# First layer normalisation of an attention and gated feed-forward block: half of the squares on VectorE, warming products regrouped

## The chip, the cores and the metric

The kernel is one program on the 8 cores of a Trainium2 chip. Each core has its own TensorE (PE), VectorE (DVE), ScalarE (ACT), GpSimd (POOL) and SyncE (SP), and the cores do not exchange data. The time is the device time of the slowest core in microseconds. Before the change it is 345.2 us, the median of three runs (344.5 to 346.25).

## The reference, cut to what matters

x is (2, 2048, 256). The block is an attention of 16 heads of 16 features whose scores are a covariance plus a product of variances, then a normalisation, then a gated feed-forward part and a second normalisation:

```python
def _layernorm(x, axis=-1, eps=1e-05):
    m = jnp.mean(x, axis=axis, keepdims=True)
    v = jnp.var(x, axis=axis, keepdims=True)
    return (x - m) / jnp.sqrt(v + eps)

x = _layernorm(x + attention(x, Wq, Wk, Wv, Wo))      # the first normalisation
h = silu(tlin(x, w1)) * tlin(x, w2)                   # 256 -> 1024
h = gelu(tlin(h, h1))                                 # 1024 -> 1024
h = gelu(tlin(h, h2))
x = _layernorm(x + tlin(h, w3))                       # 1024 -> 256
```

The feed-forward weights are ternary with one scale for each output.

## The kernel before, in words

Each core owns 512 queries of one batch row and computes keys and values of its whole row of 2048. The queries stand in four tiles of 128 rows (QT = 4), each 256 features wide. After the features of Q and K, the attention runs to about 240 us: TensorE makes scores in two layouts, VectorE takes maxima, ScalarE exponentials, TensorE the sums over keys.

What follows is the stretch that the change is about. TensorE turns the second half of the heads (L938), ScalarE and VectorE copy the turned heads, and TensorE projects with wo (L944, eight records behind the last copy). VectorE adds the residual tile by tile with a row sum (L757) and makes the negated mean of each (L744). In the first normalisation ScalarE squares each tile with its mean as bias and a row sum (`deviation`, L596), two tiles and then one square root for both (L599). VectorE takes the reciprocal of the deviation of one tile (`norm`, L748) and writes x1 of that tile (L750), four times. Behind its last square root ScalarE loads the table of Silu (L605).

TensorE in this stretch: behind the last projection stand 12 products of a constant tile (`keep_warm`, L801, `WARM_NORM[0]`), bf16, 128 by 128 by 256, whose result nobody reads. Then its stream waits for a flag, loads it into a register (L1040), waits for all 22 pieces of the feed-forward weights (L423), and branches (`pe.If`, L1096) into one of two copies of the feed-forward code: one for weights with bits below the short format, one without; these inputs take the second. That copy begins with the turns of x1: for each tile a wait for that tile of x1, two transposes into the two halves of x1T in PSUM (L1058), and 4, 3, 1 and 5 warming products behind tiles 0 to 3. ScalarE copies both halves of x1T to SBUF as the high part (L608), VectorE makes the low part (L766), and TensorE starts with eight products at L1067 and then all others at L1052. The order is written by hand; each engine runs its stream in order, and semaphores join them.

Of the kernel before, what the change touches and what calls it, by code (L numbers as in the profile page):

```python
# [20 lines left out]
F32 = mybir.dt.float32  # L21
# [4 lines left out]
ALU = mybir.AluOpType  # L26
ACT = mybir.ActivationFunctionType
# [3 lines left out]
P = 128  # L31
# [7 lines left out]
E, F = 256, 1024  # L39
# [3 lines left out]
QT = NQ // P  # L43
# [110 lines left out]
           [ITEM_AT[x] for x in (("F", 6), ("F", 7), ("F", 8), ("F", 9), ("var", "K1"))]]  # L154
SQ = 4
STAGE = 4
WARM_NORM = (12, 4, 3, 1, 5)
FRING = 4
RAW = 4
CHECK = 1024  # L160
# [6 lines left out]
def build_layer(nc, t):  # L167
    with ExitStack() as ctx:
        place_at = [-(-nc.sbuf_base // 64) * 64]

        def at(name, shape, dt, offset):
            return nc.alloc_sbuf_tensor_at(name, shape, dt, offset=offset)

        def size(shape, dt):
            n = 2 if dt == BF16 else 4
            for x in shape[1:]:
                n *= x
            return -(-n // 64) * 64

        def sb(name, shape, dt):  # L180
            offset = place_at[0]
            place_at[0] += size(shape, dt)
            return at(name, shape, dt, offset)

        def sem(name):
            return ctx.enter_context(nc.semaphore(name))
# [5 lines left out]
        scale = sb("scale", [P, 4, FC], F32)  # L192
        s3_row = sb("s3_row", [P, E], F32)
        eps = sb("eps", [P, 1], F32)
# [9 lines left out]
        neg_mean = sb("neg_mean", [P, 2, QT], F32)  # L204
        sq_sum = sb("sq_sum", [P, 2, QT], F32)
        std = sb("std", [P, 2, QT], F32)
        rstd = sb("rstd", [P, 2, QT], F32)
        junk = sb("junk", [P, E], F32)
# [32 lines left out]

        merge_at = place_at[0]
        heads = sb("heads", [P, QT, E], F32)
        headsT = sb("headsT", [P, EC, BANK], F32)
        res = sb("res", [P, QT, E], F32)
        low_sums = at("low_sums", [P, CHECK // 2], F32, place_at[0] - QT * E * 4)
# [6 lines left out]
        x1 = at("x1", [P, QT, E], F32, hid1_at + 2 * FC * BANK * 4)  # L253
# [19 lines left out]
        ring = [ps_row[:, i * BANK:(i + 1) * BANK] for i in range(FRING)]  # L273
# [27 lines left out]
        col_ready, exp_done, pv_done, sum_copied = sem("col_ready"), sem("exp_done"), sem("pv_done"), sem("sum_copied")  # L301
        turned, den_made, heads_made = sem("turned"), sem("den_made"), sem("heads_made")
        headsT_in_psum, headsT_made, second_half, projected = sem("headsT_in_psum"), sem("headsT_made"), sem("second_half"), sem("projected")
        res_made, mean_made, squared, std_made, rstd_made = (
            sem("res_made"), sem("mean_made"), sem("squared"), sem("std_made"), sem("rstd_made"))
        x1_made, x1T_in_psum, x1T_hi, x1T_lo = sem("x1_made"), sem("x1T_in_psum"), sem("x1T_hi"), sem("x1T_lo")
        w_landed = [sem(f"w_landed{m}") for m in range(len(chunks))]
        low_seen, looked_at, worst_made, worst_landed, flag_set = sem("low_seen"), sem("looked_at"), sem("worst_made"), sem("worst_landed"), sem("flag_set")
# [195 lines left out]
        def _(act):  # L504
# [85 lines left out]
            def deviation(n, first, count):  # L590

                for j in range(first, first + count):
                    act.wait_ge(mean_made, n * QT + j + 1)
                    if j > first:
                        act.wait_ge(squared, n * QT + j)
                    nc.scalar.activation(junk[:, :], res[:, j, :], ACT.Square, bias=neg_mean[:, n, j:j + 1],  # L596
                                         accum_out=sq_sum[:, n, j:j + 1]).then_inc(squared, 1)
                act.wait_ge(squared, n * QT + first + count)
                nc.scalar.activation(std[:, n, first:first + count], sq_sum[:, n, first:first + count], ACT.Sqrt, scale=1.0 / E,  # L599
                                     bias=eps[:, :]).then_inc(std_made, count)  # L600

            for j in range(0, QT, 2):
                deviation(0, j, 2)
            act.wait_ge(late_landed, 5 * DMA)
            nc.scalar.activation(spare[:, :], eps[:, :], ACT.Silu)  # L605
            for c in range(EC):
# [25 lines left out]
            for j in range(QT):  # L632
                deviation(1, j, 1)

        @block.vector
        def _(dve):
            nc.vector.memset(warm[:, :], 1.0).then_inc(warm_set, 1)

            for w in range(2):
                dve.wait_ge(wk_landed if w else wq_landed, DMA)  # L640
                for tile in range(2):
                    n = 2 * w + tile
# [99 lines left out]
            def mean(n, j):  # L742
                dve.wait_ge(res_made, n * QT + j + 1)
                nc.vector.tensor_scalar(neg_mean[:, n, j:j + 1], total[:, n, j:j + 1], -1.0 / E, None, ALU.mult).then_inc(mean_made, 1)  # L744

            def norm(n, j, dst, done):
                dve.wait_ge(std_made, n * QT + j + 1)
                nc.vector.reciprocal(rstd[:, n, j:j + 1], std[:, n, j:j + 1]).then_inc(rstd_made, 1)  # L748
                dve.wait_ge(rstd_made, n * QT + j + 1)
                nc.vector.tensor_scalar(dst[:, j, :], res[:, j, :], neg_mean[:, n, j:j + 1], rstd[:, n, j:j + 1],  # L750
                                        ALU.add, ALU.mult).then_inc(done, 1)

            for j in range(QT):
                dve.wait_ge(projected, j + 1)
                if j == 0:
                    dve.wait_ge(late_landed, 5 * DMA)
                nc.vector.scalar_tensor_tensor(res[:, j, :], wide[j], 1.0, xres[:, j, :], ALU.mult, ALU.add,  # L757
                                               accum_out=total[:, 0, j:j + 1]).then_inc(res_made, 1)
                if j >= 1:
                    mean(0, j - 1)  # L760
            mean(0, QT - 1)
            for j in range(QT):
                norm(0, j, x1, x1_made)
            for c in range(EC):
                dve.wait_ge(x1T_hi, c + 1)
                nc.vector.tensor_tensor(x1T[:, 1, c, :], x1_t[c], x1T[:, 0, c, :].bitcast(F32), ALU.subtract).then_inc(x1T_lo, 1)  # L766
# [18 lines left out]
            for j in range(QT):  # L785
# [4 lines left out]
                                               accum_out=total[:, 1, j:j + 1]).then_inc(res_made, 1)  # L790
# [6 lines left out]
        def _(pe):  # L797
            def keep_warm(n, bank):

                for _ in range(n):  # L800
                    nc.tensor.matmul(bank[:, 0:E], warm[:, 0:P], warm[:, :], start=True, stop=True)  # L801
# [140 lines left out]
            def project(c, j):  # L942

                ins = nc.tensor.matmul(wide[j], headsT[:, c, j * P:(j + 1) * P], wo[:, c, :], start=(c == 0), stop=(c == EC - 1))  # L944
                if c == EC - 1:
                    ins.then_inc(projected, 1)
# [83 lines left out]
            for j in range(QT):  # L1030
# [4 lines left out]
                project(1, j)  # L1035
            keep_warm(WARM_NORM[0], ring[0])

# [4 lines left out]
            def ffn(whole):  # L1042

                def part(x):
                    return x.bitcast(F32) if whole else x

                def product(dst, chunks, pair, ready, first_ready):
                    for c in range(chunks):
                        if first_ready:
                            pe.wait_ge(ready, c + 1)  # L1050
                        for r in range(2):
                            ins = nc.tensor.matmul(dst, *pair(c, r), start=(c == 0 and r == 0), stop=(c == chunks - 1 and r == 1))  # L1052
                    return ins

                for j in range(QT):
                    pe.wait_ge(x1_made, j + 1)
                    for c in range(EC):
                        ins = nc.tensor.transpose(x1_t[c][:, j * P:(j + 1) * P], x1[:, j, c * P:(c + 1) * P], ident[:, :])  # L1058
                        if j == QT - 1:
                            ins.then_inc(x1T_in_psum, 1)  # L1060
                    keep_warm(WARM_NORM[j + 1], ring[0])

                for r in range(2):
                    for c in range(EC):
                        pe.wait_ge(x1T_lo if r else x1T_hi, c + 1)
                        for i in range(2):
                            ins = nc.tensor.matmul(ring[i], part(weights[i][:, c, 0:P]), part(x1T[:, r, c, :]),  # L1067
                                                   start=(c == 0 and r == 0), stop=(c == EC - 1 and r == 1))
                            if c == EC - 1 and r == 1:
                                ins.then_inc(up_made, 1)  # L1070
                for o in range(1, FC):
                    for i in range(2):
                        if 2 * o + i >= FRING:
                            pe.wait_ge(raw_made if i else gate_made, o - 1)
                        product(ring[(2 * o + i) % FRING], EC,
                                lambda c, r: (part(weights[i][:, c, o * P:(o + 1) * P]), part(x1T[:, r, c, :])),
                                None, False).then_inc(up_made, 1)
                for i in range(2):
                    for o in range(FC):
                        if o >= FRING:  # L1080
                            pe.wait_ge(layer_hi[i], o - FRING + 1)
                        elif i == 1:
                            pe.wait_ge(layer_hi[0], FC - FRING + o + 1)
                        else:
                            pe.wait_ge(raw_made if o % 2 else gate_made, FC - 1 + o // 2)
                        product(ring[o % FRING], FC,
                                lambda c, r: (part(weights[2 + i][:, c, o * P:(o + 1) * P]), part(hid[i][:, r, c, :])),
                                layer_lo[0] if i else lo1_made, o == 0).then_inc(layer_made[i], 1)
                for j in range(QT):
                    product(wide[j], FC,  # L1090
                            lambda c, r: (part(hid[0][:, r, c, j * P:(j + 1) * P]), part(weights[4][:, c, :])),
                            layer_lo[1], j == 0).then_inc(down_made, 1)
# [60 lines left out]
```

## Time and profile before

| | us |
|---|---|
| median of the runs | 345.2 (344.5 to 346.25) |
| the profiled execution | 347.33 |
| its slowest core, first to last instruction (core 1) | 345.5 |
| its fastest core (core 6) | 339.2 |
| TensorE busy on core 1 | 318.1 |
| VectorE busy | 224.8 |
| ScalarE busy | 218.1 |
| GpSimd busy | 92.9 |

The profiled execution is one run among several; 1.8 us of its time lie outside the span of the slowest core. PE, DVE, ACT and POOL name the engines; PEld is the weight load of TensorE, PEldq its sequencer's own instructions. A granted clock of 1.00 is TensorE's 2.4 GHz, 0.50 its 1.2 GHz. L12 is line 12 of the kernel before.

### The profile page before, as it was taken

The page shows a single profiled execution, that of the slowest core. Times are in us where ns is not written, and L with a number is a line of the kernel's source. Part 1 is how long each engine was busy: PE and PEld are TensorE (multiplying, and loading weights), DVE is VectorE, ACT ScalarE, POOL GpSimd, SP SyncE. Part 2 cuts the span into 40 slices and gives each one's busy share as a digit, 9 for nine tenths or more (in the row PEclk, how much of TensorE's full clock was granted, in tenths as well). Part 3 has the DMA queues.
Part 4 walks back from the last instruction along what each step waited for, and adds up shares of the span by engine and source line. Part 5 has one row for each costly group of instructions (what it writes and reads, how often), then busy time and mean ns, then how long its engine had stood idle before and what let it go on. Part 6 is the DMA issues. An engine that isn't in the chain of part 4 may idle for free.

```text
span 345.5 us, 9122 instructions; the slowest of 8 cores (339.2 to 345.5 us)
## 1 busy us (share of the span) xinstructions
PE 318.1 (92%) x3957; PEld 190.9 (55%) x3957; DVE 224.8 (65%) x303; ACT 218.1 (63%) x405; POOL 92.9 (27%) x126
## 2 busy tenths in 40 slices
PE   2997998899989899999999999999879999999994
PEld 0345354344445445454554555745568888888884
DVE  3564888988898888888988898922426612112125
ACT  1575223777878787888888888999536643233253
POOL 4117438465345225443254333000000000000000
PEclk9999999999999999999999999999969999999999
DMA  7556273873640772606322140000000000000001
GB/s 187 188 189 165 73 261 90 200 226 106 160 155 2 203 222 76 233 9 197 117 69 76 46 124 2 4 4 2 4 2 2 1 0 2 0 0 0 3 0 61
DMA packets 14729, 29.90 MB, mean 87 GB/s; under 512 B 2819, under 2 KB 8531, under 8 KB 14687
## 3 DMA queue, kind: packets, MB, share of 16 engines
q1 hardware_dynamic: 10431, 16.61, 15.6%
q0 software_dynamic: 4256, 12.67, 13.4%
q8 instruction: 33, 0.54, 0.6%
q14 instruction: 9, 0.07, 0.1%
HBM read 24.32 MB, written 4.95 MB: 85 GB/s over the span
## 4 chain that ended last, share of the span: by engine, by line
PE 76%; DVE 8%; ACT 8%; DMA 4%; issue 3%; SPq 1%; ACTq 0%
PE ps_row L1052 21%; PE ps_sum L911 15%; PE ps_row L859 14%; PE ps_col L898 13%; DVE part_max L674 5%; ACT probs L576 4%; PE ps_col L810 3%; PE ps_col L835 2%; PE ps_col L884 2%; DMA x_in<-in_x_keys 2%; PE ps_col L1052 2%; DMA K<-k_rows 2%; DVE rest L659 1%; DMA q_rows<-stage 1%; ACT junk L596 1%
## 5 line engine op out<-in xcount | busy, mean ns | idle before, releaser
L674 DVE TENSOR_REDUCE part_max<-ps_row 128x2 f32<-128x1024 f32 x128 | 151.8, 1220 | 19.8 <-PE ps_row L859 17.3
L576 ACT ACTIVATE probs<-ps_col 128x512 f32<-128x512 f32 x256 | 136.8, 598 | 25.6 <-PE ps_col L898 23.3
L859 PE MATMUL ps_row<-K,Q 108*32 108x512 bf16 x1024 | 83.8, 380 | 6.3 <-DVE part_max L674 4.1
L898 PE MATMUL ps_col<-Q,K 108*32 108x512 bf16 x1024 | 88.6, 380 | 0.7 <-ACT probs L576 0.6
L911 PE MATMUL ps_sum<-probs,V 128*17 128x256 f32 (+1 forms) x928 | 83.5, 402 | 4.6 <-ACT probs L576 4.5
L1052 PE MATMUL ps_row<-hid,weights 128*128 128x512 f32 x256 | 59.9, 395 | 0.0
L1052 PEld LDWEIGHTS ps_row<-hid,weights 128*128 128x128 f32 x256 | 48.1, 188 | 11.6
L859 PEld LDWEIGHTS ps_row<-K,Q 108*32 108x32 bf16 x1024 | 32.6, 109 | 38.3 <-DVE part_max L674 11.4
L898 PEld LDWEIGHTS ps_col<-Q,K 108*32 108x32 bf16 x1024 | 32.1, 96 | 32.0 <-ACT probs L576 11.8
L770 DVE TENSOR_TENSOR hid<-raw,hid 128x512 fp32r<-128x512 f32 x24 | 16.5, 689 | 48.5 <-ACT hid L630 48.4
L911 PEld LDWEIGHTS ps_sum<-probs,V 128*17 128x17 f32 x928 | 28.8, 98 | 25.1 <-ACT acc L535 7.2
L438 POOL CAST low_bits<-weights 128x512 f32<-128x512 uint16 x28 | 17.1, 610 | 81.3 <-DVE part_max L674 38.1
L440 POOL TENSOR_TENSOR low_sums<-low_sums,low_bits 128x512 f32<-128x512 f32 x28 | 35.8, 1277 | 2.3
L629 ACT ACTIVATE raw<-ps_row,scale 128x512 f32<-128x512 f32 x16 | 11.1, 691 | 38.0 <-PE ps_row L1052 38.0
L810 PE MATMUL ps_col<-x_in,w_c 128*128 128x512 f32 x28 | 16.2, 720 | 6.9 <-DMA x_in<-in_x_keys 6.9
L344 POOL DMA_DIRECT2D Q<-q_rows x24 | 13.7, 722 | 15.0 <-DMA q_rows<-stage 15.0
L513 ACT ACTIVATE sq<-ps_col 128x512 f32<-128x512 f32 x7 | 4.2, 598 | 20.1 <-PE ps_col L810 19.9
L835 PE MATMUL ps_col<-w_in,x_in 128*128 128x256 f32 x64 | 15.7, 389 | 0.0
L835 PEld LDWEIGHTS ps_col<-w_in,x_in 128*128 128x128 f32 x64 | 11.7, 190 | 6.0 <-issue 4.7
L810 PEld LDWEIGHTS ps_col<-x_in,w_c 128*128 128x128 f32 x28 | 6.1, 230 | 14.3 <-issue 13.7
L1052 PE MATMUL ps_row<-x1T,weights 128*128 128x512 f32 x56 | 13.2, 396 | 0.0
L1052 PEld LDWEIGHTS ps_row<-x1T,weights 128*128 128x128 f32 x56 | 10.5, 188 | 2.5
(105 smaller groups left out, 248.7 us busy)
## 6 DMA issues: line engine op xcount, KB each, us to landing
weights<-in_ffn_h POOLq DMA_DIRECT2D x16, 512.0 KB, 5.1
K<-k_rows SPq DMA_DIRECT2D x15, 216.0 KB
k_rows<-stage SPq DMA_DIRECT2D x8, 384.0 KB, 5.7
weights<-in_ffn_w POOLq DMA_DIRECT2D x6, 512.0 KB, 8.0
K<-k_rows SPq DMA_DIRECT2D x15, 144.0 KB
x_in<-in_x_keys SPq DMA_DIRECT2D x4, 512.0 KB, 7.7
K<-k_rows SPq DMA_DIRECT2D x17, 72.0 KB
q_rows<-stage SPq DMA_DIRECT2D x2, 384.0 KB, 3.2
```

The costliest lines, as they stand in the source:

```text
L344: eng.dma_start(dst[BLOCKS[b]:BLOCKS[b + 1], cols], own[:, parts, cols]).then_inc(landed, DMA)
L438: nc.gpsimd.tensor_copy(low_bits[:, :], chunk_view(m)[:, part].bitcast(U16)[:, ::2]).then_inc(low_seen, 1)
L440: nc.gpsimd.tensor_tensor(low_sums[:, :], low_sums[:, :], low_bits[:, :], ALU.add).then_inc(low_seen, 1)
L576: nc.scalar.activation(probs[g % 2][:, e, :], ps_col[RING_AT[("col", k)] % CRING][:, :], ACT.Exp).then_inc(exp_done, 1)
L674: nc.vector.reduce_max(dst, src, AX_X).then_inc(row_free, 1)
L770: nc.vector.tensor_tensor(dst[:, 1, o, :], raw[o % RAW][:, :], dst[:, 0, o, :].bitcast(F32), ALU.subtract).then_inc(lo_done, 1)
L810: ins = nc.tensor.matmul(piece_bank[("F", f)][:, :], w_c[w][:, kc, tile * P:(tile + 1) * P], x_in[:, c, kc, :], start=(kc == 0), stop=(kc ...
L835: ins = nc.tensor.matmul(piece_bank[("V", v)][:, j * E:(j + 1) * E], x_in[:, c, kc, first + j * P:first + (j + 1) * P], w_in[2][:, kc, :], ...
L859: ins = nc.tensor.matmul(ps_row[quarter:quarter + 32, at:at + BANK], Q[p % SLOTS][side][0:ROWS, queries], K[p % SLOTS][side][0:ROWS, c * B ...
L898: ins = nc.tensor.matmul(ps_col[at % CRING][quarter:quarter + 32, :], K[p % SLOTS][side][0:ROWS, tt * P + quarter:tt * P + quarter + 32], ...
L911: ins = nc.tensor.matmul(ps_sum[32 * e:32 * e + VD, queries], V[:, tt, 2 * (g // 8) + side, :], probs[g % 2][:, e, queries], start=(g == f ...
L1052: ins = nc.tensor.matmul(dst, *pair(c, r), start=(c == 0 and r == 0), stop=(c == chunks - 1 and r == 1))
```

## The change

Tiles 1 and 3 are squared on VectorE: (res - mean) times res with a row sum, behind all four means. ScalarE squares tiles 0 and 2 only, and then makes the two square roots, each for two tiles. VectorE takes one reciprocal for two tiles. `WARM_NORM` becomes (24, 7): 24 warming products behind the projection and ahead of the flag, none between the turns, 7 behind the last turn. The second normalisation keeps its form; only its semaphore counts change.

```diff
-WARM_NORM = (12, 4, 3, 1, 5)
+WARM_NORM = (24, 7)
...
+        junk_odd = at("junk_odd", [P, E], F32, merge_at)
...
                     if j > first:
-                        act.wait_ge(squared, n * QT + j)
+                        act.wait_ge(squared, QT // 2 + j)
...
-                act.wait_ge(squared, n * QT + first + count)
+                act.wait_ge(squared, QT // 2 + first + count)
...
             for j in range(0, QT, 2):
-                deviation(0, j, 2)
+                act.wait_ge(mean_made, j + 1)
+                nc.scalar.activation(junk[:, :], res[:, j, :], ACT.Square, bias=neg_mean[:, 0, j:j + 1],
+                                     accum_out=sq_sum[:, 0, j:j + 1]).then_inc(squared, 1)
+                act.wait_ge(squared, j // 2 + 1)
+            for j in range(0, QT, 2):
+                act.wait_ge(squared_odd, j // 2 + 1)
+                nc.scalar.activation(std[:, 0, j:j + 2], sq_sum[:, 0, j:j + 2], ACT.Sqrt, scale=1.0 / E, bias=eps[:, :]).then_inc(std_made, 2)
...
             mean(0, QT - 1)
-            for j in range(QT):
-                norm(0, j, x1, x1_made)
+            for j in range(1, QT, 2):
+                dve.wait_ge(mean_made, j + 1)
+                nc.vector.scalar_tensor_tensor(junk_odd[:, :], res[:, j, :], neg_mean[:, 0, j:j + 1], res[:, j, :], ALU.add, ALU.mult,
+                                               accum_out=sq_sum[:, 0, j:j + 1]).then_inc(squared_odd, 1)
+                dve.wait_ge(squared_odd, j // 2 + 1)
+            for j in range(0, QT, 2):
+                dve.wait_ge(std_made, j + 2)
+                nc.vector.reciprocal(rstd[:, 0, j:j + 2], std[:, 0, j:j + 2]).then_inc(rstd_made, 2)
+                dve.wait_ge(rstd_made, j + 2)
+                for i in (j, j + 1):
+                    nc.vector.tensor_scalar(x1[:, i, :], res[:, i, :], neg_mean[:, 0, i:i + 1], rstd[:, 0, i:i + 1],
+                                            ALU.add, ALU.mult).then_inc(x1_made, 1)
...
                         if j == QT - 1:
                             ins.then_inc(x1T_in_psum, 1)
-                    keep_warm(WARM_NORM[j + 1], ring[0])
+                keep_warm(WARM_NORM[1], ring[0])
```

## Rows read from the trace of the kernel before

**Rows 1.** The cores, of them core 4: span, mean granted clock.
```profile
core 4: 345.1 us, clock 0.981
```

**Rows 2.** The chain that ended last, core 1: start us, us, what.
```profile
252.27 0.36 issue
...
259.81 72.81 PE ps_row L1052 x312
```

**Rows 3.** Timeline of PE, core 1: start us, us, what, [idle before it].
```profile
246.13 0.70 PE L944 MATMUL ps_sum<-wo,headsT 128*128 128x256 f32 x2 [0.47 <-ACT headsT L588]
246.67 1.46 PE L944 MATMUL ps_col<-wo,headsT 128*128 128x256 f32 x6
247.96 1.47 PE L801 MATMUL ps_row<-warm 128*128 128x256 bf16 x12
252.63 0.69 PE L1058 MATMUL ps_row<-ident,x 128*128 128x128 f32 x2 [3.19 <-DVE x L750]
...
259.65 6.70 PE L1052 MATMUL ps_row<-x1T,weights 128*128 128x512 f32 x28
```

**Rows 4.** Timeline of DVE and ACT, core 1, first normalisation.
```profile
247.84 0.51 ACT L596 ACTIVATE junk<-res,neg_mean 128x256 f32<-128x256 f32 x1 [1.75 <-DVE neg_mean L744]
...
249.75 0.41 DVE L750 TENSOR_SCALAR x<-res,neg_mean,rstd 128x256 f32<-128x256 f32 x1
```

**Rows 5.** Lines 1040 and 1096, core 1: duration ns min/median/max, start us.
```profile
L1040 PEldq TENSOR_LOAD <-flag x1: 489/489/489, 246.7 to 246.7; - x1
...
L1096 PEldq COMPARE_BRANCH  x1: 3763/3763/3763, 248.8 to 248.8; - x1
```

**Rows 6.** Line 1096, core 4.
```profile
L1096 PEldq COMPARE_BRANCH  x1: 3320/3320/3320, 249.7 to 249.7; - x1
```

**Rows 7.** 244 to 260 us, cores 1, 4, 5: busy PE, PEld, DVE, ACT, POOL, granted clock.
```profile
244.00:260.00 16.00, 12.33 (x67) 9.79 (x66) 6.44 (x28) 6.96 (x18) 0.00 (x0) 0.79 0.01 3
...
244.00:260.00 16.00, 12.77 (x97) 9.87 (x96) 6.74 (x29) 8.18 (x19) 0.00 (x0) 0.89 0.01 3
...
244.00:260.00 16.00, 12.65 (x73) 10.05 (x72) 8.02 (x27) 8.91 (x20) 0.00 (x0) 1.00 0.01 3
```

**Rows 8.** Timeline of PE, core 5.
```profile
251.29 0.44 PE L1058 MATMUL ps_row<-ident,x 128*128 128x128 f32 x2 [2.84 <-DVE x L750]
251.56 0.60 PE L801 MATMUL ps_row<-warm 128*128 128x256 bf16 x4
252.00 0.38 PE L1058 MATMUL ps_row<-ident,x 128*128 128x128 f32 x2
...
252.87 0.38 PE L1058 MATMUL ps_row<-ident,x 128*128 128x128 f32 x2
...
253.83 2.16 PE L1067 MATMUL ps_row<-x1T,weights 128*128 128x512 f32 x8
255.83 8.56 PE L1052 MATMUL ps_row<-x1T,weights 128*128 128x512 f32 x36
```

**Rows 9.** Timeline of PE, core 4.
```profile
253.12 0.45 PE L1058 MATMUL ps_row<-ident,x 128*128 128x128 f32 x2 [2.75 <-DVE x L750]
...
259.02 5.29 PE L1052 MATMUL ps_row<-x1T,weights 128*128 128x512 f32 x22
```

**Rows 10.** Timeline of DVE, core 1, second normalisation.
```profile
341.13 0.42 DVE L789 SCALAR_TENSOR_TENSOR res<-y,x 128x256 f32<-128x256 f32 x1
```

**Rows 11.** Timeline of ACT, core 5.
```profile
253.18 1.09 ACT L608 ACTIVATE x1T<-ps_row 128x512 fp32r<-128x512 f32 x2 [1.56 <-PE ps_row L1058]
```

**Rows 12.** Timeline of PE early in the kernel, core 4 and then core 1.
```profile
33.34 1.06 PE L859 MATMUL ps_row<-K,Q 108*32 108x512 bf16 x16 [1.90 <-DMA K<-k_rows]
...
34.50 1.06 PE L859 MATMUL ps_row<-K,Q 108*32 108x512 bf16 x16 [1.99 <-DMA K<-k_rows]
```

**Rows 13.** 34 to 36 us, core 4 and then core 1; columns as in rows 7.
```profile
34.00:36.00 2.00, 2.00 (x11) 0.88 (x4) 1.98 (x2) 0.00 (x0) 1.15 (x1) 0.74 0.06 15
...
34.00:36.00 2.00, 1.50 (x17) 0.77 (x18) 1.18 (x2) 0.00 (x0) 1.49 (x2) 1.00 0.31 105
```

More of the change, by code:

```diff
@@ L303, in build_layer @@
         headsT_in_psum, headsT_made, second_half, projected = sem("headsT_in_psum"), sem("headsT_made"), sem("second_half"), sem("projected")
-        res_made, mean_made, squared, std_made, rstd_made = (
-            sem("res_made"), sem("mean_made"), sem("squared"), sem("std_made"), sem("rstd_made"))
+        res_made, mean_made, squared, squared_odd, std_made, rstd_made = (
+            sem("res_made"), sem("mean_made"), sem("squared"), sem("squared_odd"), sem("std_made"), sem("rstd_made"))
         x1_made, x1T_in_psum, x1T_hi, x1T_lo = sem("x1_made"), sem("x1T_in_psum"), sem("x1T_hi"), sem("x1T_lo")
```

## Prediction, made before the changed kernel was run

> **What bounds the kernel now.** I read the cores first: core 1 ends last at 345.5 us, with core 4 only 0.4 us ahead of it [rows 1], so the change is worth what it is worth on these two. Next comes the chain that ended last: from the first normalisation it runs ScalarE, VectorE, then TensorE for the whole feed-forward part, whose products are 72.81 us without a break [rows 2]. Whatever brings their first product forward brings the end forward by as much. The question is therefore only when L1052 starts.
>
> The chain says that TensorE's turns of x1 waited for VectorE's last x1 tile, 0.36 us before [rows 2]. That name is wrong. The first turn needs only the first x1 tile, written by 249.75 + 0.41 = 250.16, and starts at 252.63, 2.5 us later [rows 3, 4]. Between the warming products and the turns TensorE's own instruction stream has a load of the flag into a register (L1040), the waits for the weights, and the branch of the `If` (L1096). The rows of these two lines show the load at 246.7 and the branch from 248.8 for 3.763 us, so until 252.56; the first turn follows 0.07 us later [rows 3, 5]. On core 4 the branch takes 3.32 us, from 249.7 to 253.0, and the turn starts at 253.12 [rows 6, 9]. **The branch is the gate**; the x1 tiles lie ready behind it.
>
> Two more things in these rows carry the forecast. The load runs at 246.7, when the array is at the third of the 8 records of L944 and has not begun the warming products (247.96) [rows 3, 5]. So the sequencer runs ahead of the array: by 5 products and 12 warming products, each with its weight load, that is 34 instructions. And while the branch lasts the array runs dry: the warming products of core 1 end at 249.44, then 3.19 us idle [rows 3]. Over the 16 us around that idle time the granted clock is 0.79 on core 1, 0.89 on core 4 and 1.00 on core 5, which was idle for 2.84 us [rows 7, 8]: between the two levels, 1.2 and 2.4 GHz, 0.89 is 0.11 x 16 / 0.5 = 3.5 us at the lower one, 0.79 is 6.7 us. The other five cores, which rows 7 leave out, read 0.89 too, so seven of eight fell. What that costs: from first turn to first L1052, core 5 needs 255.83 - 251.29 = 4.54 us, core 4 5.90, core 1 7.02 [rows 3, 8, 9].
>
> **The change part by part.**
>
> Squares, statistics and reciprocals. Now x1 tile 3 is ready at 252.27 [rows 2]. After: two squares on VectorE at about 0.5 us each (the nearest row is the residual sum of the last stage, same form, both inputs in SBUF, 0.42 [rows 10]; the reading of its sum comes on top), starting behind the last mean at 248.8, so to 249.8. ScalarE squares tiles 0 and 2 meanwhile (about 0.7 each, 247.84 to 249.3 [rows 4]), two square roots follow the odd squares and end at about 250.15. VectorE then has one reciprocal and two x1 tiles twice, 0.82 per pair: tile 0 at 250.45 (0.3 later than now), tile 3 at 251.6 (0.65 earlier). Value on the path: **nothing**, from both sides, because the turns start after 252.5 in either version and the last of them 0.7 later. It would count only if the branch ended over 2 us earlier. The ScalarE table load for Silu, which sits behind the square roots, moves 0.65 earlier with them; nobody waits for it.
>
> The warming products ahead of the branch, 12 to 24. On the array they add 12 x 0.107 = 1.28 us (core 5: 4 take 0.44 net, 251.56 to 252.00 [rows 8]), so they end at 250.72 on core 1. They stand ahead of the load and the branch in the stream, so what counts is what they cost the sequencer. It was released with the array at 246.13 (both wait there for headsT), and had issued 16 instructions of L944 and 24 of the warming at 246.7: 40 in 0.57 us, 14 ns each [rows 3, 5]. Twenty-four more: 24 x 0.014 = 0.34 us. That holds if the sequencer may stand that far ahead; the load would then run at 247.0, with the array near its fourth record of L944, so about 56 instructions ahead. The rows show 34. Bounds: 0.2 us (part of the 0.57 is not issue) and, if 34 is the limit, the load waits until 17 of the 24 warming products are left, 247.96 + 7 x 0.107 = 248.7, 2.0 us later than now. I take 0.3: nothing in the rows says that 34 is a limit, it is what had been issued when the load came. The branch itself I leave at its 3.3 to 3.8.
>
> The Trainium skill, page "Advanced Engine Details and Errata", section "Engine Queue Depths", gives TensorE a queue of 64 instructions on trn2; the 16 + 48 instructions fit in it exactly, and by it the delay is the 0.3, not 2.0. The same page, section "Control Flow Timing", gives a compare-and-branch as about 108 ns, where the rows here have 3763 ns: by the page's price the turns would wait for x1 and the change would gain what its last tile gains, 0.65. The measurement decides, and that case is out.
>
> The 4 + 3 + 1 products between the turns go. At full clock they cost 8 x 0.107 = 0.86 us between the first and the last turn, at the low clock 8 x 0.213 = 1.70 (core 5 starts turn 4 1.58 after turn 1 [rows 8]). Cover: none, all lie on the path.
>
> The 5 products behind the turns become 7. At full clock L1067 waits for ScalarE's first copy of x1T anyway: on core 5 the copy starts 0.31 after the last turn starts and is done at 253.75, L1067 starts 253.83 [rows 8, 11]; 7 products end at about 253.84 in its time. Cost 0.0 to 0.02. At the low clock the two cost up to 0.43.
>
> **Sum at full clock**: turn 1 +0.3 later; from turn 1 to L1052 4.54 - 0.86 + 0.02 = 3.70. If the clock stays: core 4 gains 5.90 - 3.70 - 0.3 = **1.9 us**, core 1 gains 7.02 - 3.70 - 0.3 = 3.0. In the profiled execution core 4 would then end last at 345.1 - 1.9 = 343.2, against its span of 345.5 and a time of 347.33 with the 1.8 us around it, so 345.0. That execution is 2.1 above the median of the runs, in part through core 1's long stretch at the low clock. On the median I count core 4's gain, the common one: 345.2 - 1.9 = **343.3**.
>
> **Does the clock stay?** The idle time falls from 2.72 to 3.19 us to: branch end +0.3, warming end +1.28, so 1.75 to 2.2 us. Nearest rows: with 2.7 to 3.2 idle it fell on 7 of 8 cores. Early in the kernel core 4 was idle for 1.90 us and its clock then fell (0.74 from 34 to 36 us); core 1 was idle for 1.99 and kept 1.00 [rows 12, 13]. So it is near even, and leans to kept because the work on both sides is denser here.
>
> **Rivals.**
>
> The clock still falls. Core 4's 3.5 us at the lower level cost it 5.90 - 4.54 = 1.36; now turns, warming and L1067 follow each other without a gap, and such a stretch costs up to half of itself, so 1.36 to 1.75, about 1.5. Turn 1 to L1052 is then 5.2, and the gain 5.90 - 5.2 - 0.3 = 0.4: 344.8. For it: the early core 4 row. Against: core 5, which kept the clock at 2.84.
>
> The warming pushes the branch (the other side, slower). If the sequencer may be no further ahead than the rows' 34 instructions, the load comes 2.0 later, the idle grows from 3.2 to 3.9 us, the clock falls as now, and only the 8 products come back, 0.9 to 1.1 net of the two added: 345.2 + 2.0 - 1.0 = 346.2. It decides from the point where 12 more products delay the load by more than what leaves the turns, about 0.9 us. If the load were tied to the array's last product in full, the push would be 1.28 and the result 345.6; but the load is shown ahead of the first. A second stretch at the low clock, as on core 1 (1.1 more), would give 347.3.
>
> The change does less than it says: the normalisation part is worth nothing, as said, in all cases; if the clock had stayed in both versions only 0.86 - 0.3 = 0.5 would be left: 344.7. It falls in with the first rival's range.
>
> **How the numbers follow.** Clock kept 0.5: 343.3, own range 342.4 to 344.0 (issue 0.2 to 0.5, core 1's larger gain, spread of the runs 344.5 to 346.25). Clock falls on a core that ends last, or only 0.5 us is left, 0.35: 344.8 (344.2 to 345.3). Pushed 0.12: 346.2, of it 0.04 above 346.9. Something larger to the good 0.03. The range takes the first two cases and the near end of the third: 342.4 to 345.7. Within 0.5%, about what a measurement of this kernel can tell from no change, is 343.5 to 346.9; the likeliest case lies on that border, so a little over half of it and the last counts as faster: 0.36; slower 0.06; the rest 0.58.
>
> **What would show it.** In the profile after: the load of L1040 0.85 us behind the first L944 record in place of 0.57 (right), or inside the warming products (pushed). The branch again 3.3 to 3.8, its end 0.1 ahead of the first turn, x1 tile 3 ready before that. Idle before the first turn 1.75 to 2.2. Turn 1 to L1052 about 3.7 with the granted clock at 1.00, over 5 with it at 0.5. Wrong would be: a turn that starts right at the end of an x1 tile, a branch of a different length (the code behind it has moved), or a stretch of low clock that comes elsewhere, as at the end of the kernel.

## The result, and the profile after

The kernel after the change takes 347.15 us against 345.14 us for the kernel before, both medians of 20 runs on the same chip: a ratio of 1.0049, 95% interval 1.003 to 1.0069. It is slower by 0.5%, where 343.3 us was forecast with a range up to 345.7. Two runs before and three after, in which cores ran disturbed at a lower clock and took 365 us and more, are left out of the ratio: it compares the means of the others, 345.2 and 346.9 us.

In the text, times written as S + t are counted from S, the start of the first record of the second half of the projection (L961 after, L944 before), since the cores reach it at different times; the rows show the profile's own times. On core 3, which ended last, the timeline of PE after the change reads (start, us, what, idle before):

```profile
244.82 0.70 PE L961 MATMUL ps_sum<-wo,headsT 128*128 128x256 f32 x2 [0.47 <-ACT headsT L589]
245.35 1.46 PE L961 MATMUL ps_col<-wo,headsT 128*128 128x256 f32 x6
246.65 2.78 PE L818 MATMUL ps_row<-warm 128*128 128x256 bf16 x24
253.32 1.97 PE L1075 MATMUL ps_row<-ident,x 128*128 128x128 f32 x8 [3.89 <-issue]
255.08 1.70 PE L818 MATMUL ps_row<-warm 128*128 128x256 bf16 x7
256.43 3.30 PE L1084 MATMUL ps_row<-x1T,weights 128*128 128x512 f32 x8
259.57 1.79 PE L1069 MATMUL ps_row<-x1T,weights 128*128 128x512 f32 x7
```

These answer to [rows 3]. The first turn is at S + 8.50; on core 1 before it was at S + 6.50. The idle time ahead of it is 3.89 us where 1.75 to 2.2 was forecast. The rows of the load and of the branch on the same core (line, operation, duration in ns, start) answer to [rows 5]:

```profile
L1057 PEldq TENSOR_LOAD <-flag x1: 487/487/487, 247.3 to 247.3; - x1
...
L1113 PEldq COMPARE_BRANCH  x1: 3911/3911/3911, 249.4 to 249.4; - x1
```

The load starts 2.5 us behind S, in the middle of the warming products, where it had started 0.6 behind S. On every core it is the same: S + 2.51 after, S + 0.56 before (the rows round starts to a tenth; the differences here are taken from the trace's own starts). VectorE's part, the same core:

```profile
247.39 0.48 DVE L771 SCALAR_TENSOR_TENSOR junk_odd<-res,neg_mean 128x256 f32<-128x256 f32 x1
...
247.91 0.48 DVE L771 SCALAR_TENSOR_TENSOR junk_odd<-res,neg_mean 128x256 f32<-128x256 f32 x1
...
248.75 0.73 DVE L779 TENSOR_SCALAR x<-res,neg_mean,rstd 128x256 f32<-128x256 f32 x2
...
249.60 0.73 DVE L779 TENSOR_SCALAR x<-res,neg_mean,rstd 128x256 f32<-128x256 f32 x2
```

The last x1 tile is ready at 250.33, S + 5.51, 0.6 us earlier than before (S + 6.12), and then lies there for 3 us. In the chain of waits of this core the step in front of the turns now carries no engine's name; it is time in which the profile counts nothing:

```profile
249.60 0.74 DVE x L779 x2
250.34 2.98 issue
253.32 1.97 PE ps_row L1075 x8
```

The granted clock over the 16 us around the gap, cores 3 and 5, answers to [rows 7]:

```profile
244.00:260.00 16.00, 11.64 (x61) 9.41 (x59) 6.23 (x25) 5.21 (x12) 0.00 (x0) 0.79 0.01 2
...
244.00:260.00 16.00, 12.02 (x103) 9.48 (x103) 7.28 (x31) 7.16 (x15) 0.00 (x0) 1.00 0.01 3
```

Three cores (1, 4, 5) kept the full clock; two (0, 7) spent 3.4 us at the 1.2 GHz level, three (2, 3, 6) 6.8 us. In means over the eight cores, read from each core's timeline:

| mean of 8 cores, us | before | after |
|---|---|---|
| load of the flag, from S | 0.56 | 2.51 |
| branch starts | 2.68 | 4.53 |
| branch lasts | 3.47 (3.29 to 3.76) | 3.61 (3.31 to 3.96) |
| first turn | 6.21 | 8.20 |
| first turn to first product of the main loop | 5.88 | 5.00 |
| the same on cores at full clock | 4.54 | 3.66 |
| first product of the main loop, from S | 12.09 | 13.20 |
| from there to the end | 86.04 | 86.03 |

So the change put 1.99 us in front of the first turn and took 0.88 out behind it: 1.1 us later in the mean. The time moved by 1.7 us by the ratio (1.0 to 2.4 by its interval). The slowest core sets it, and in this profile of the kernel before one core of eight had the long stretch at the low clock, in this one after three have, and one of them ended last. Over all runs in the ratio, 3.3 of the eight cores had a mean granted clock under 0.99 after the change, and in 16 of the 17 the core that ended last was one of them; for the kernel before, in 33 runs timed on another chip beside the first experiments, it was 1.1 of eight, and 17 of 33. A mean does not say where in the kernel the clock was low, so that this makes up the rest of the 1.7 us is likely and not shown.

### The profile page after: what moved, and what is told of

It is laid out like the page before. It is cut to its first block, busy times and chain, and to the rows that moved or that the text cites. A ratio compares the mean times of both kernels' runs of the same rounds, so it can differ in the third digit from the quotient of the medians.

```text
span 345.7 us, 9134 instructions; the slowest of 8 cores (339.5 to 345.7 us)
## 1 busy us (share of the span) xinstructions
PE 318.3 (92%) x3963; PEld 191.4 (55%) x3963; DVE 224.7 (65%) x305; ACT 217.1 (63%) x401; POOL 92.9 (27%) x126
## 4 chain that ended last, share of the span: by engine, by line
PE 79%; DVE 7%; ACT 6%; issue 3%; DMA 3%; SPq 1%; ACTq 0%; DVEq 0%
PE ps_row L1069 21%; PE ps_sum L928 16%; PE ps_row L876 14%; PE ps_col L915 13%; DVE part_max L681 4%; ACT probs L577 4%; PE ps_col L827 4%; PE ps_col L852 2%; DMA x_in<-in_x_keys 2%; PE ps_col L901 2%; PE ps_col L1069 2%; PE ps_row L827 2%; DMA K<-k_rows 1%; PE ps_row L1084 1%; PE ps_row L947 1%
```

## The experiments

Each kernel is timed beside the kernel before on the same chip. "First product" is the first product of the feed-forward main loop, counted from S, mean of the eight cores.

### e1: 12 products ahead again

```diff
-WARM_NORM = (24, 7)
+WARM_NORM = (12, 7)
```

> The changed kernel with 12 warming products ahead of the flag in place of 24; the VectorE squares, the pairwise reciprocals, and 7 products behind the turns stay. Measured from the first record of the second half of the projection (S). Theory, the sequencer can be only some 34 instructions ahead of the array: the load of the flag is back at S + 0.56 (it was at S + 2.51 with 24), the first turn at S + 6.2, idle before it about 3.0, turns to first L1069 product 3.66 at full clock and about 5.2 with one stretch at the low clock; time 0.8 us under the kernel before, ratio 0.9975. Rival, the VectorE squares or the regrouping behind the branch make the loss: load at S + 0.56, but the time stays at or over that of the kernel before, ratio 1.002 to 1.005.

Measured: ratio 0.9969 (0.9945 to 0.9993). The load is back at S + 0.56 on all cores, the first turn at S + 6.38, first product at S + 11.54. Core 1:

```profile
242.91 0.70 PE L961 MATMUL ps_sum<-wo,headsT 128*128 128x256 f32 x2 [0.47 <-ACT headsT L589]
...
249.53 1.57 PE L1075 MATMUL ps_row<-ident,x 128*128 128x128 f32 x8 [3.32 <-issue]
...
254.72 7.63 PE L1069 MATMUL ps_row<-x1T,weights 128*128 128x512 f32 x32
```

From the turns to the main loop it takes 5.19 us on this core, as forecast for one stretch at the low clock; all eight cores had one. With one number set back the loss has turned into a gain, so neither the squares on VectorE nor the regrouping behind the branch made it.

### e2: the old normalisation with the new warming products

```diff
-WARM_NORM = (12, 4, 3, 1, 5)
+WARM_NORM = (24, 0, 0, 0, 7)
```

(against the kernel before)

> The kernel before with its own normalisation, and only the warming products changed as in the change: 24 ahead, none between the turns, 7 behind. Theory, the normalisation is worth nothing because x1 lies ready long before the branch ends: load at S + 2.5, first turn at S + 8.2, last x1 tile at S + 6.1, ratio to the kernel before as the whole change, 1.005. Rival, the VectorE squares cost: ratio under 1.000.

Measured: ratio 1.003 (1.0007 to 1.0054). Load at S + 2.51, first turn at S + 8.23, last x1 tile at S + 6.12, first product at S + 13.13, against 13.20 with the whole change. The slower sign is there without the new normalisation. The ratio is somewhat under that of the whole change, but the two intervals overlap and the stretch in the trace agrees to 0.07 us: the normalisation counts for nothing that shows here.

### e3: 6 products ahead

```diff
-WARM_NORM = (24, 7)
+WARM_NORM = (6, 7)
```

> The changed kernel with 6 products ahead. Queue theory: 16 + 12 = 28 instructions lie between S and the load, fewer than 34, so nothing holds the load and it starts at S or before, up to 0.6 us earlier than S; first turn at S + 5.2 to 5.8. Rival, the sequencer is held at the wait of the projection and then pays 14 ns for each instruction: load at S + 0.4, first turn at S + 6.0. In both the warming ends at S + 2.5 and TensorE idles about 3 us; time 0.5 to 1 us under that of 12 ahead by the first theory, 0.2 by the second, if the clock falls alike.

Measured: ratio 0.9947 (0.992 to 0.9975). The load starts at S + 0.09, the first turn at S + 5.79, first product at S + 10.97, 0.57 before e1, with one stretch at the low clock on all eight cores as there. Neither forecast of the load hit: it is later than "at S or before" and earlier than the 0.4 of a price for each instruction. The first turn fell into the range of the first (5.2 to 5.8). Twenty-eight instructions lie between S and the load, and the load comes less than 0.1 us behind S. So my 14 ns for each instruction was wrong as well: the 0.56 us before the change had not been issue time. What the load waited for at S is the point when headsT arrives, for which the first of those instructions waits; in e4, with 16 in between, the load is at S + 0.05 on every core.

### e5: 18 products ahead

```diff
-WARM_NORM = (24, 7)
+WARM_NORM = (18, 7)
```

> The changed kernel with 18 warming products ahead of the flag. From the runs with 6, 12 and 24 (load at S + 0.09, 0.56 and 2.51, S being the first record of the second half of the projection) the theory is that the load starts when some 33 instructions are left in front of it on the array: with 18 that is one product into the warming, 0.64 us before the point with 24, so S + 1.87; branch at S + 3.9, first turn at S + 7.3 to 7.9. Rival, a fixed price for each product ahead (0.16 us for each, the mean of the three): load at S + 1.5.

Measured in a single run, which says nothing about the time: load at S + 1.85 on all eight cores (1.87 forecast, 1.5 by the rival). Core 0, whose S is 244.95:

```profile
L1057 PEldq TENSOR_LOAD <-flag x1: 490/490/490, 246.8 to 246.8; - x1
```

Now these points tell how far the sequencer may be ahead. The 8 records of the projection take the array to S + 1.83, and each warming product 0.109 more. With 24 ahead the load comes at S + 2.51, 0.68 behind the first of them, when 7 have started and 17 have not. With 18 it comes at S + 1.85, when the first has started and 17 have not. With 12 it comes at S + 0.56, in the third record of the projection, when 5 of these and 12 of the others, again 17, have not started. **The load starts when 17 products are left in front of it that have not started**, and not before headsT is there (6 ahead, 13 left). By the trace's own starts it comes 0.02 us behind the start of a product on every core of every kernel with 12, 18 or 24 ahead of the load, and the weight load of the first of the 17 has then begun too: 33 instructions are left, where the prediction counted 34. As every product here has its weight load, the runs do not tell a limit in products from one in instructions.

The Trainium skill, page "Advanced Engine Details and Errata", section "Engine Queue Depths", gives TensorE 64 entries. By it the load would have come at once with 18 ahead (52 instructions) and with 24 (64). In the runs the load comes only when 33 are left, and the measurement decides.

### e10: 24 products ahead and nothing else

```diff
-WARM_NORM = (12, 4, 3, 1, 5)
+WARM_NORM = (24, 4, 3, 1, 5)
```

(against the kernel before)

> The kernel before with one number changed: 24 products ahead in place of 12; 4, 3, 1 and 5 behind the turns and the old normalisation stay. Theory, this is the loss by itself: load at S + 2.51, first turn at S + 8.2, then 4.54 at full clock or 5.9 with one stretch at the low clock to the first L1052 product, 2 us behind the kernel before; ratio 1.006, over the whole change's 1.0049 by about the 0.9 us that the products between the turns cost. Rival, the loss of the change is in the missing products between the turns: ratio 1.000 to 1.002.

Measured: ratio 1.0055 (1.0032 to 1.0078); load at S + 2.51, first turn at S + 8.14, first product at S + 13.77, 1.7 us behind the kernel before. From turn to main loop it is 4.54 on the three cores at full clock, as before the change. This one number is enough to make the loss.

### e4: load and waits ahead of the warming products

```diff
-            keep_warm(WARM_NORM[0], ring[0])
             pe.wait_ge(flag_set, 1)
             some = pe.value_load(flag[0:1, 0:1], min_val=0, max_val=LOW_HALF * CHECK)
...
             for m in range(len(chunks)):
                 chunk_landed(pe, m)
+            keep_warm(WARM_NORM[0], ring[0])
             with pe.If(some != 0):
```

> The changed kernel with the wait for the flag, its load and the waits for the weights moved ahead of the 24 warming products, so that only the branch stands behind them. Theory, the queue holds whatever stands behind the warming products: the load and the waits (about 2.1 us of sequencer time) then run while the array works on the projection, the branch starts at S + 2.8 to 3.2 instead of S + 4.53, first turn at S + 6.3 to 6.8, warming ends near S + 4.9, idle 1.5 to 1.9 us and the clock stays at full on most cores; turn to first L1069 product 3.66; ratio about 0.994. Rival, the load waits until the array has finished all in front of it, or the idle time is not what drops the clock: first turn at S + 8, or the low clock as before, ratio 0.998 to 1.005.

Measured: ratio 0.9943 (0.9913 to 0.9973). Core 1:

```profile
L1054 PEldq TENSOR_LOAD <-flag x1: 494/494/494, 244.3 to 244.3; - x1
```

```profile
244.28 0.70 PE L961 MATMUL ps_sum<-wo,headsT 128*128 128x256 f32 x2 [0.47 <-ACT headsT L589]
...
246.41 2.78 PE L818 MATMUL ps_row<-warm 128*128 128x256 bf16 x24
250.92 1.09 PE L1072 MATMUL ps_row<-ident,x 128*128 128x128 f32 x8 [1.73 <-issue]
251.85 0.93 PE L818 MATMUL ps_row<-warm 128*128 128x256 bf16 x7
...
254.58 7.63 PE L1066 MATMUL ps_row<-x1T,weights 128*128 128x512 f32 x32
```

The same 24 products, but the load at S + 0.05, the branch at S + 2.79, the first turn at S + 6.39. The clock stayed at full on all eight cores, the turns reach the main loop in 3.66, and the first product is at S + 10.06, 2.0 us ahead of the kernel before. This is nearly the profile that the prediction had described for the change itself. The branch too shows the limit: it starts 0.68 us into the warming products, with 17 of 24 not started, on all eight cores.

### e6: the same with 12

```diff
-WARM_NORM = (24, 7)
+WARM_NORM = (12, 7)
```

(against e4)

> The kernel of e4 (load and waits ahead of the warming products, only the branch behind them) with 12 warming products in place of 24. The branch starts when load and waits are through and 12 products are issued, S + 2.4; first turn at S + 5.9 to 6.4; the warming starts behind the waits, at about S + 2.1, and ends at S + 3.5, so TensorE idles 2.4 to 2.9 us. Theory, the clock falls with the length of the idle time (it stayed on 8 of 8 cores at 1.4 to 2.0 us, fell on 8 of 8 at 2.9 to 3.5): it falls on some of the cores, and turns to first L1066 product is 3.66 on the others, 5.2 on these; ratio 0.994 to 0.998. Rival, what keeps the clock is the number of warming products, not the gap: it falls on all cores.

Measured: ratio 0.9919 (0.989 to 0.9947), better than the 0.994 to 0.998 of the forecast, from e4 not to be told apart. Branch at S + 2.26, first turn at S + 5.94, first product at S + 9.98. The clock fell on two of eight cores. Core 2, which kept it, and then core 1, which didn't:

```profile
249.82 1.09 PE L1072 MATMUL ps_row<-ident,x 128*128 128x128 f32 x8 [2.05 <-DVE x L779]
```

```profile
249.60 1.73 PE L1072 MATMUL ps_row<-ident,x 128*128 128x128 f32 x8 [2.58 <-DVE x L779]
```

By the timelines' own idle figure, which is 0.17 us less than the one I used in the expectations because it ends with the modelled tail of the last product, the clock fell on 0 of 8 cores at 1.3 to 1.8 us idle (e4), 2 of 8 at 2.05 to 2.6, and 8 of 8 at 2.7 to 3.3 (e1). With 12 warming products it was kept on six cores here and on none in e1, so their number by itself is not what keeps it.

### e7: without TensorE's waits for the weights

```diff
-            for m in range(len(chunks)):
-                chunk_landed(pe, m)
             keep_warm(WARM_NORM[0], ring[0])
             with pe.If(some != 0):
```

(against e6; the flag is made only after all pieces have landed, so its wait covers them)

> The kernel of e6 without TensorE's 22 waits for the weights. They are implied: the flag is made after VectorE and GpSimd have waited for all pieces, so its wait stands for them. Theory, the branch is the gate and everything in front of it counts: branch at S + 1.3, first turn possible at S + 4.6 to 5.2; now x1 is near: its first tile is ready at S + 4.3, its last at S + 5.5, so the last turn starts at S + 5.6 to 5.9 and the first L1066 product at S + 8.5 to 8.9 (12.1 in the kernel before), idle under 2 us and full clock; ratio 0.990. Rival, the branch fetch is not what the turns wait for: no more than 1.1 us gained over e4, or the first turn stays at S + 6.

Measured: ratio 0.9895 (0.9864 to 0.9926). Core 3:

```profile
244.22 0.70 PE L961 MATMUL ps_sum<-wo,headsT 128*128 128x256 f32 x2 [0.47 <-ACT headsT L589]
...
248.74 1.49 PE L1072 MATMUL ps_row<-ident,x 128*128 128x128 f32 x8 [1.22 <-DVE x L779]
250.06 0.93 PE L818 MATMUL ps_row<-warm 128*128 128x256 bf16 x7
250.80 2.16 PE L1081 MATMUL ps_row<-x1T,weights 128*128 128x512 f32 x8
252.80 9.49 PE L1066 MATMUL ps_row<-x1T,weights 128*128 128x512 f32 x40
```

The branch starts at S + 0.99 and ends between S + 4.4 and 4.9, by core. But the first product is at S + 8.57 to 8.59 on all eight: the spread of the branch is gone, because the last x1 tile (S + 5.51) has become the bound. The clock stayed at full on all eight. The branch came earlier than the S + 1.3 of the forecast; the rest fell into its ranges but for the first turn, on some cores up to 0.13 us early.

### e8: the same with the old normalisation

```diff
-            for j in range(1, QT, 2):
...
-            for j in range(0, QT, 2):
...
+            for j in range(QT):
+                norm(0, j, x1, x1_made)
```

(against e7; ScalarE's two calls of `deviation` come back as well)

> The kernel of e7 with the normalisation of the kernel before (all squares on ScalarE, a reciprocal for each tile). Theory, here the normalisation is on the path: last x1 tile at S + 6.1, last turn S + 6.2, first product of the feed-forward loop at S + 9.15, 0.3 to 0.6 us behind e7; ratio 0.9915. Rival, the normalisation counts in neither: equal to e7 within 0.1 us in the traces.

Measured: ratio 0.9918 (0.9891 to 0.9945). The last x1 tile is at S + 6.12. Core 6 kept the clock and has its first product at S + 9.17, 0.59 behind e7, as forecast. The other seven are at S + 10.6 to 10.7, which was not forecast: their clock fell. Cores 6 and 0:

```profile
247.56 0.66 PE L1055 MATMUL ps_row<-ident,x 128*128 128x128 f32 x4 [1.17 <-DVE x L750]
248.74 0.96 PE L1055 MATMUL ps_row<-ident,x 128*128 128x128 f32 x4 [0.53 <-DVE x L750]
```

```profile
247.52 0.66 PE L1055 MATMUL ps_row<-ident,x 128*128 128x128 f32 x4 [1.26 <-DVE x L750]
248.61 1.01 PE L1055 MATMUL ps_row<-ident,x 128*128 128x128 f32 x4 [0.44 <-DVE x L750]
```

The gap ahead of the first turn is as short as in e7 (1.2 to 1.8 us), but on these two cores a second one stands between the turns of tiles 1 and 2, which wait for x1. The two differ by little and fell on different sides; why so much as seven of eight fell, these rows do not tell.

### e9: the same with products between the turns

```diff
-WARM_NORM = (12, 7)
+WARM_NORM = (12, 4, 3, 1, 5)
```

(against e8; the products stand behind each turn again)

> The kernel of e8 (load first, no waits for the weights, 12 ahead, old normalisation) with the old products behind the turns, 4, 3, 1 and 5, in place of 7 behind the last. In e8 the turns wait for x1 and the clock fell on 7 of 8 cores although TensorE idled only 1.4 to 1.9 us before the first turn. Theory, where the turns wait for x1 the products between them are free and keep the clock: the 4 and the 3 fit into the 1.6 us between x1 tile 1 and tile 2, the 1 costs 0.1 at most, last turn S + 6.2 to 6.4, first product of the feed-forward loop at S + 9.1 to 9.4 with full clock on most cores, against 10.68 in e8 on the cores whose clock fell; ratio 0.989 to 0.990. Rival, the clock falls with the idle time ahead of the first turn, whatever stands between the turns: S + 10.7 again, ratio 0.992.

Measured: ratio 0.9893 (0.9854 to 0.9932). No core lost the clock in this stretch; first product at S + 9.18 to 9.48. Core 1:

```profile
249.29 0.44 PE L1055 MATMUL ps_row<-ident,x 128*128 128x128 f32 x2 [1.64 <-DVE x L750]
249.56 0.60 PE L801 MATMUL ps_row<-warm 128*128 128x256 bf16 x4
...
251.83 2.15 PE L1064 MATMUL ps_row<-x1T,weights 128*128 128x512 f32 x8
```

Where the turns wait for x1, the products between them cost up to 0.3 us and save the clock of seven cores in these two profiles. All runs that count in the ratios agree: a mean granted clock over 0.994 was held by 2.2 of eight cores in e8 and by 7.5 of eight in e9. The ratios of the two, 0.9918 and 0.9893, have intervals that overlap, so that the time gained by it is read from the traces alone. Where the turns do not wait, as in the kernel that the change was made on, the products cost 0.88.

## Why the prediction was wrong

**The step that failed** is "Twenty-four more: 24 x 0.014 = 0.34 us ... I take 0.3: nothing in the rows says that 34 is a limit, it is what had been issued when the load came." It was the limit, but for one instruction (33). The prediction had counted the 34 instructions, had the price if they were a limit (2.0 us) and gave it 0.12. The term that it put at 0.3 us measured 1.95: the load came that much later with 24 ahead (after the change, e2 and e10) and back at its old place with 12 (e1); branch and first turn followed, 1.85 and 1.99 later. The 14 ns for an instruction, from the same two rows, were the wait for the limit divided by the instructions; e3 shows the load less than 0.1 us behind S with 28 in between. A single row where the sequencer is N ahead cannot tell "N is all it may" from "N is what it had time for"; taking the second, against a bound that the text itself worked out, was the mistake.

**The clock.** "Does the clock stay?" hung on the idle time shrinking to 1.75 to 2.2 us; it grew to 3.3 to 3.9. Near the forecast idle time the clock did stay: on 8 of 8 cores in e4, at 1.3 to 1.8 us, mostly below the forecast, and on the four cores of e6 between 2.0 and 2.4, so the near even chance leaned too little to kept. At 3.3 to 3.9 it is mixed in the profile after: kept on three cores, fallen for 3.4 us on two and for 6.8 on three. In both profiles the stretches add up to 27 us over the eight cores.

**The branch is the gate**: right. The turns start less than 0.1 us after its end in both kernels, and e7 shows what comes when it goes earlier. "The branch of a different length": it did not move beyond its spread by core, 3.29 to 3.97 us over all runs.

**The normalisation is worth nothing on the path**: right for this kernel (e2 has the loss without it, e1 the gain with it). Its own price was right as well: last tile 0.61 earlier (0.65 forecast), odd squares 0.48 and 0.09 for the reading of the sum (0.5). Behind an earlier branch it is worth 0.6 us (e7 against core 6 of e8).

**The products between the turns**: 0.86 forecast, 0.88 measured (4.54 to 3.66 at full clock), and the 7 behind cost nothing that shows (3.70 forecast).

**The rival that came true** is the pushed branch: 346.2 us, "2.0 later ... 0.9 to 1.1 net of the two added"; in the means over the cores it is 1.99 and 0.88. The measured median is 1 us above it. For a second stretch at the low clock, which it priced at 1.1 more and gave little chance, the prediction wrote 347.3. That fits the core that ends last: core 3 after has 6.25 from turn to main loop where core 0 has 4.91. In e2, with the same warming products, the time moved by the 1.0 us of the means alone, so how much the long stretches add is not settled.

## What to carry to other kernels

Filler work in front of an instruction that the sequencer executes itself (a register load, a branch) is not free even when the array has time: here such an instruction started only once no more than 17 products were left ahead of it, and between 18 and 24 each further product put the load off by 0.11 us. Put register loads and standing waits in front of the filler, leave only the branch behind it, and drop waits that another wait implies; on top of this change, with 12 products ahead, that brought the kernel to 0.9895 of its time before. In these kernels filler between steps that waited for another engine paid by the clock it kept; between steps that did not wait it was only in the way.

## What the runs showed of the hardware that I had not expected

The compare-and-branch took 3.29 to 3.97 us on every core of every kernel. The trace shows what it does meanwhile. Of the transfers of core 1 before the change there is one in the microsecond from 249 (queue and kind, packets, MB, share of the 16 engines):

```profile
q8 instruction: 1, 0.02, 8.0%
```

It is a packet of 16 KB of the kind instruction, so program code; it starts 1.06 us behind the branch and takes 1.28. On all 96 cores of the twelve profiles just one such packet starts during the branch, 0.9 to 1.6 us after its start, and the branch ends 1.4 to 1.5 us after the packet has landed; a core with a late or slow packet has a long branch. The Trainium skill, page "Runtime: NRT & Kernel Launch", section "Instruction fetch mechanics", says that a taken branch to code outside the fetched window stalls for a fetch; the trace agrees. No run here moved the target, so what a near one would cost is not shown.

The sequencer's run ahead ends at the same count, 17 products left, at four points of two kinds (the load with 12, 18 and 24 products ahead; the branch of e4), on every core.

In this stretch a clock that fell did so for 3.4 us or twice that. The idle times of 3.3 to 3.9 us left more cores at full clock (three of eight in the profile after, in e2 and in e10, one in e5) than those of 2.7 to 3.4 did (one of eight before the change, none in e1 and e3), at the price of longer stretches on others. Why was not settled.
